# Copying the transposed first norm, the queries and the keys of a cross attention out of PSUM on ScalarE instead of VectorE

**Trace summary.** The page is one execution under the profiler, slowest core; times in us unless marked ns, Lnnn a source line. Parts: engine busy times, 40 slices in busy tenths (PEclk is TensorE's granted clock), DMA queues, the critical chain, the costliest instruction groups (busy, mean ns, idle before and its releaser), DMA issues.

```text
span 117.8 us, 2771 instructions
## 1 busy us (share of the span) xinstructions
PE 108.7 (92%) x878; PEld 87.3 (74%) x878; DVE 90.4 (77%) x357; ACT 66.0 (56%) x148; POOL 43.0 (37%) x92
## 2 busy tenths in 40 slices
PE   5999999999999999996978989999999999999940
PEld 2487665657655867766955688999999999999930
DVE  4867989897289899695668999678899889348772
ACT  4058799656638635786061589944252496332340
POOL 7900069999899869700110700000250003000000
PEclk9999999999999999999999999999999999999995
DMA  3999975829970000000000000000000000100001
GB/s 65 336 406 330 403 235 146 237 78 208 237 275 6 0 8 0 0 0 0 6 0 0 0 0 0 0 3 6 0 0 6 0 3 0 45 0 6 3 0 45
DMA packets 9118, 9.10 MB, mean 77 GB/s; under 512 B 1040, under 2 KB 7184, under 8 KB 8976
## 3 DMA queue, kind: packets, MB, share of 16 engines
q1 hardware_dynamic: 8384, 8.00, 23.0%
q10 hardware_dynamic: 720, 0.93, 2.3%
HBM read 7.39 MB, written 1.54 MB: 76 GB/s over the span
## 4 chain that ended last, share of the span: by engine, by line
PE 79%; DVE 13%; issue 4%; ACT 2%; POOL 1%; DVEq 0%
PE psum L1051 77%; DVE masked L733 2%; DVE after L792 1%; DVE x L764 1%; DVE nm L785 1%; PE psum L1266 1%; PE psum L1220 1%; ACT probsT L497 1%; DVE pair_r L800 1%; POOL rs_ln L369 1%; DVE rsum L741 1%; DVE Vs L671 1%; DVE nm L780 1%; DVE pre L890 1%; DVE stats L754 0%
## 5 line engine op out<-in xcount | busy, mean ns | idle before, releaser
L557 ACT ACTIVATE Q<-psum 128x256 f32<-128x256 f32 x32 | 12.1, 385 | 18.5 <-PE psum L1051 17.7
L733 DVE CUSTOM_DVE_ANT_0 masked<-cf,psum 128x128 bf16<-128x128 f32 x64 | 18.8, 349 | 4.6 <-issue 4.0
L497 ACT ACTIVATE probsT<-psum 128x384 f32<-128x384 f32 x32 | 15.4, 490 | 11.5 <-PE psum L1051 11.1
L1051 PE MATMUL psum<-x_hi,gat_hi 128*128 128x256 f32 x64 | 19.3, 302 | 0.0
L905 DVE TENSOR_TENSOR probsT<-psum,Q 128x256 f32<-128x256 f32 x32 | 13.1, 420 | 7.0 <-PE psum L1051 5.3
L1051 PE MATMUL psum<-x_hi,gat_lo 128*128 128x256 f32 x64 | 17.9, 280 | 0.0
L1051 PE MATMUL psum<-x_lo,gat_hi 128*128 128x256 f32 x64 | 17.9, 279 | 0.0
L368 POOL TENSOR_SCALAR sd<-mv 128x2 f32<-128x2 f32 x5 | 1.1, 221 | 41.9 <-DVE mv L757 31.0
L1051 PE MATMUL psum<-lin_s,probsT 128*128 128x128 f32 x128 | 16.4, 276 | 0.0
L1051 PEld LDWEIGHTS psum<-lin_s,probsT 128*128 128x128 f32 x128 | 15.3, 191 | 0.0
L361 POOL TENSOR_SCALAR_AFFINE_SELECT probsT<-probsT 128x256 f32<-128x256 f32 x32 | 12.2, 413 | 1.4 <-ACT probsT L497 1.1
(11 more groups left out here) (158 smaller groups left out, 220.2 us busy)
## 6 DMA issues: line engine op xcount, KB each, us to landing
after<-gating SPq DMA_DIRECT2D x8, 256.0 KB, 7.4
lin_s<-linear SPq DMA_DIRECT2D x1, 1024.0 KB, 6.3
ctxT_s<-ctxT SPq DMA_DIRECT2D x1, 512.0 KB, 6.4
wx_s<-w_x ACTq DMA_DIRECT2D x1, 512.0 KB, 6.6
cb<-const_b SPq DMA_DIRECT2D x1, 384.0 KB, 6.6
Q<-q_pieces SPq DMA_DIRECT2D x2, 192.0 KB, 3.5
K<-k_pieces SPq DMA_DIRECT2D x2, 192.0 KB, 4.9
cf<-const_f SPq DMA_DIRECT2D x1, 320.0 KB, 4.4
```

The costliest lines, as they stand in the source:

```text
L497: A(probsT[:, m % 8, :], turned_bank(m)[:, 0:BLOCKS * P], ACT.Exp, scale=-1.0).then_inc(S["exp_done"], 1)
L557: A(gl[:, n % 4, :], banks[FBANKS[n % 3]][:, 0:T], ACT.Gelu_apprx_tanh).then_inc(S["gl_done"], 1)
L733: ins = V.tensor_tensor_reduce(out=masked[:, m % 2, cols], in0=mask[:, P * (1 - t):], in1=score_bank(m)[:, cols], scale=-1.0, scalar=-FORB ...
L1051: return nc.tensor.matmul(out, lhsT, rhs, start=start, stop=stop, **kw)
```

**Starting point.**

- time, median of 3 runs: 120.53 us (120.51 to 121.24)
- profiled execution, its own time: 119.61 us
- span of the profiled execution: 117.8 us
- TensorE (PE) busy: 108.7 us, 92%
- VectorE (DVE) busy: 90.4 us, 77%
- ScalarE (ACT) busy: 66.0 us, 56%
- GpSimd (POOL) busy: 43.0 us, 37%
- mean granted TensorE clock: 0.989 of full speed
- chain that ended last: PE 79%, DVE 13%, issue 4%, ACT 2%, POOL 1%

**Reference program.**

```python
x = layernorm(x + self_attention(x))            # 16 heads of 8 channels, causal
# cross attention of x (char) and the context (sub), scale = 1/sqrt(128)
Q_char = x @ Wq_c.T + bq_c
K_char = x @ Wk_c.T + bk_c
V_char = x @ Wv_c.T + bv_c
char2sub = softmax(Q_char @ K_sub.T * scale) @ V_sub
sub2char = interp(softmax(Q_sub @ K_char.T * scale) @ V_char)
gate = sigmoid([char2sub, sub2char] @ Wg.T + bg)
x = layernorm(x + gate * char2sub + (1 - gate) * sub2char)
x = layernorm(x + experts(x))
```

**Patch.** Three copies out of PSUM go from VectorE's list to ScalarE's, for both batches: `x1T`, `QcT` and `KcT`. The query's `(q + b) * scale` becomes `q * scale + b * scale`, with `b * scale` made once at the start by VectorE (`qcbias`). In ScalarE's list the copy of batch 0's `x1T` stands between the exponentials of heads 27 and 28, and that of its queries and keys between head 28 and `v_out(0)`. For batch 1 they stand before and after `gate_of(0)`. TensorE's list is unchanged.

```diff
+        qcbias = sb("qcbias", [P, 1])
...
+            def x1T_out(b):
+                act.wait_ge(S["xt_mm"], b + 1)
+                A(x1T[:, b * T:(b + 1) * T], bk(b, "A")[:, 0:T], ACT.Copy).then_inc(S["xt_done"], 1)
+
+            def qk_out(b):
+                act.wait_ge(S["qkc_mm"], b + 1)
+                c = slice(b * T, (b + 1) * T)
+                A(QcT[:, c], bk(b, "A")[:, 0:T], ACT.Identity, scale=XSCALE, bias=qcbias[:, :])
+                A(KcT[:, c], bk(b, "A")[:, T:2 * T], ACT.Identity, bias=smcol("bk_c")).then_inc(S["qkc_done"], 1)
...
             sums(0)
-            for n in range(20, 29):
+            for n in range(20, 28):
                 exps(n)
+            x1T_out(0)
+            exps(28)
+            qk_out(0)
             v_out(0)
             exps(29)
...
             table(tanh_set)
+            x1T_out(1)
             gate_of(0)
+            qk_out(1)
             v_out(1)
...
+                V.tensor_scalar(qcbias[:, :], smcol("bq_c"), XSCALE, None, ALU.mult)
...
-            def qk_out(b):
-                dve.wait_ge(S["qkc_mm"], b + 1)
-                c = slice(b * T, (b + 1) * T)
-                V.tensor_scalar(QcT[:, c], bk(b, "A")[:, 0:T], smcol("bq_c"), XSCALE, ALU.add, ALU.mult)
-                V.tensor_scalar(KcT[:, c], bk(b, "A")[:, T:2 * T], smcol("bk_c"), None, ALU.add).then_inc(S["qkc_done"], 1)
...
             maxes(27)
-            xT_out(0, 0)
             maxes(28)
             maxes(29)
-            qk_out(0)
             maxes(30)
...
             s2c_out(0)
-            xT_out(0, 1)
             mix(0)
-            qk_out(1)
             norm2_in(0)
```

More of the change, by code:

```diff
@@ L765, in norm_out, with x2T_out @@
                                     ALU.subtract, ALU.mult).then_inc(S[done], 1)
[L767 to L770, removed]
-            def qk_out(b):
-                dve.wait_ge(S["qkc_mm"], b + 1)
-                c = slice(b * T, (b + 1) * T)
-                V.tensor_scalar(QcT[:, c], bk(b, "A")[:, 0:T], smcol("bq_c"), XSCALE, ALU.add, ALU.mult)
-                V.tensor_scalar(KcT[:, c], bk(b, "A")[:, T:2 * T], smcol("bk_c"), None, ALU.add).then_inc(S["qkc_done"], 1)
+            def x2T_out(b):
+                dve.wait_ge(S["x2t_mm"], b + 1)
+                V.tensor_copy(x2T[:, b * T:(b + 1) * T], bk(b, "A")[:, 0:T]).then_inc(S["x2t_done"], 1)
             def max1(t):
@@ L983, in _ @@
             p1_norm(2)
-            xT_out(1, 0)
+            x2T_out(0)
             p1_norm(3)
@@ L1008, in _ @@
             acts_of(10)
-            xT_out(1, 1)
+            x2T_out(1)
             add_expert(3)
```

**Forecast.** The prediction took TensorE as the limit in batch 0 and the experts, and VectorE, busy with the mix, as holding up batch 1's score products: 120.53 + 1.0 - 0.35 = 121.2 us, range 120.6 to 121.8.

**Effect.** Slower: a run takes 0.71% more time than it did.

| | before | after |
|---|---|---|
| time, median of 22 runs side by side | 120.00 us | 120.81 us |
| ratio of the times | | 1.0071, 95% interval 1.0052 to 1.0090 |
| span of the profiled execution | 117.8 us | 118.5 us |
| DVE busy | 90.4 us | 88.3 us |
| ACT busy | 66.0 us | 67.7 us |

The change made the kernel slower by 0.7%: 0.0071 times 120.0 is 0.85 us, with an interval of 0.62 to 1.08 us. The ratio leaves out one of the 22 executions after the change (121.86 us, at a lower granted TensorE clock, 0.98), so it is not exactly the quotient of the two medians.

The account below looks back on a forecast made before the run.

Parts of the forecast that it names:

- a loss of 1.0 us in batch 0: Batch 0, 43 to 49 us: TensorE is the limit, the first score product starts 1.0 us later, passed on to batch 1.
- a smaller gain of 0.35 us in batch 1: Batch 1, 61 to 64 us: ScalarE is free while VectorE is busy with the mix; score products start about 0.35 us earlier.
- The level of 121.2 us: Whole kernel: the forecast time after the change, 120.53 + 1.0 - 0.35 us.
- The forecast idle time of 0.85 us: Batch 0: x1T's copy stands behind head 27's exponential on ScalarE, so TensorE idles about 0.85 us before the queries-and-keys product.
- The copies of queries and keys in batch 0: Batch 0, ScalarE: two copies of about 0.4 us each, only after head 28's exponential ends near 46.7 us.
- the case that the prediction named as faster: Later slack between score products and softmax takes up TensorE's batch 0 stall, batch 1 keeps its gain: 120.2 us.
- an earlier x1T gives nothing: Batch 1: copying x1T earlier gains nothing, since the gate's product stands ahead on TensorE.
- the experts pass the sum on unchanged: Experts behind batch 1: bound by TensorE, they pass on the sum of plus 1.0 and minus 0.35 us.

**Why the prediction was right.**

The prediction had a loss of 1.0 us in batch 0 and a smaller gain of 0.35 us in batch 1, or 0.65 us more in all. Measured were 0.85 us more (ratio 1.0071, interval 1.0052 to 1.0090). Direction and main cause were right; the sizes missed in batch 1 and behind it. The level of 121.2 us started from 120.53 us for the kernel before, which took 120.00 us when measured beside the change (120.81 us), so the difference is what can be compared.

**The main cause: x1T of batch 0 waits for its place in ScalarE's list.** The transpose ends at 43.48 us after the change, but ScalarE takes the copy only behind head 27's exponential, which starts at 44.01. The copy starts at 44.40, and TensorE idles for 0.69 us until it is done. Moving this one copy alone to that place made the kernel slower by a ratio of 1.0069 (interval 1.0045 to 1.0093), nearly the loss of the whole change, though without batch 1's gain. Putting it one place ahead, before that exponential, with all else as in the change, gave 0.9970 (0.9936 to 1.0003), and the product for queries and keys again started 0.91 us after the transpose (0.93 before, 1.76 with the change). The forecast idle time of 0.85 us shows as 0.69 us, while the start of the product slipped by 0.83 us. The Trainium skill, page "PSUM — Partial Sum Buffer", section "Engine vs sequencer instructions", says that the queues of ScalarE and VectorE are strictly first in, first out and that matrix products start in program order; the trace agrees, as ScalarE is idle for 0.68 us up to 44.01, and in the last 0.53 us of it the transpose is finished while its copy waits behind an exponential that isn't ready.

**The engine is not the cause, the place is.** As a copy, ScalarE's is slightly shorter: 0.38 us against VectorE's 0.42 for x1T, and one place earlier in ScalarE's list it holds nothing up, as just said. And with the copy left on VectorE but one place later, behind head 28's maxima, TensorE waited 0.27 us and the first score product came 0.41 us later; the time rose by 0.33% with an interval of 0.9999 to 1.0066, so there the trace shows it and the time only supports it.

**The copies of queries and keys in batch 0, right in size.** The forecast was that they stand behind head 28's exponential and take about 0.4 us each, and that the first score product comes 1.0 us later in all. Measured was 0.99 us (4.37 against 3.38 us from the transpose); 0.84 us of it comes with x1T alone, so these two copies add only 0.15 us. The two copies started 0.36 us apart and each took 0.47 to 0.48. The Trainium skill, page "ScalarE: Activation LUTs", section "What ACT_TABLE_LOAD costs", gives 186 ns + 0.833 ns per element, 93 ns more for a bias read from a tile, and 93 ns of overlap between neighbours: an estimate of 399 and 492 ns for 256 elements, close to the traced 380 and 470 to 480.

**The delay was passed on in full.** Batch 1's transpose came 1.07 us later behind batch 0's (18.15 against 17.08 us), so the case that the prediction named as faster, slack between the score products and the softmax that takes up the stall, did not occur. The 2.1 us of work taken off VectorE over both batches bought nothing in batch 0: head 30's maxima started at 46.42 us instead of 46.00, after 1.51 us of idle time, because the score products that they read came 0.79 us later (45.96 us instead of 45.17).

**Batch 1: one mechanism right, a second one missed.** Forecast was a gain of 0.35 us, because ScalarE is free where VectorE is busy with the mix (its sum takes the end of the product for queries and keys as 62.56 us where 61.41 + 1.13 is 62.54, and writes 63.43 for 63.44, slips of no weight). Measured was 0.52 us (3.61 to 3.09 us from the transpose to the score product), and with batch 1 alone changed the kernel ran at 0.9952 (interval 0.9919 to 0.9984). What failed is the forecast that an earlier x1T gives nothing because the gate's product stands ahead of it on TensorE. Before, x1T was copied at 60.93 us and done at 61.35, just too late for TensorE to run on from the gate's product without a gap: the next product started 0.98 us behind it and took 1.13 us. With x1T on ScalarE these are 0.87 and 1.03. With only batch 1's queries and keys moved, and its x1T left on VectorE, the gain was 0.33 us, close to the forecast 0.35; x1T gave the other 0.18 to 0.19 us.

**Behind batch 1 a loss of 0.2 us was not foreseen.** The forecast was that the experts pass the sum on unchanged. From the first to the last expert products the kernel took 41.78 us after the change, 41.56 before. In the trace of after, VectorE sits idle 0.75 us within batch 1's mix, against 0.40 before:

```profile
80.63 0.43 DVE L821 SCALAR_TENSOR_TENSOR after<-res,arena 128x256 f32<-128x256 f32 x1 [0.40 <-DVE arena L818]
```

```profile
81.46 0.43 DVE L831 SCALAR_TENSOR_TENSOR after<-res,arena 128x256 f32<-128x256 f32 x1 [0.75 <-DVE arena L828]
```

The same 0.75 appears in the run that copied batch 0's x1T ahead of head 27's exponential (41.84 us) and in none of the six other profiles, which have 41.56 to 41.64 us and 0.34 to 0.40 us at this place. What makes it longer was not found: ScalarE's tanh, for which the mix waits, starts 0.11 us behind VectorE's halving before and after. The two kernels with the longer wait are those that took all of these copies off VectorE and so have the same list there; whether that plays a part, no run tested. So 1.07 - 0.51 + 0.22 gives the 0.78 us of the trace, inside the interval of the times, and the forecast 0.65 was near it partly by luck, because the larger gain of batch 1 and this loss partly cancel.

**What to carry to other kernels.**

Work moved to an idle engine is worth its place in that engine's list, not its idle share: look at what stands ahead of it and when that becomes ready. Where the consumer is the limiting engine and has nothing queued in between, each tenth of a microsecond that the copy waits is lost (batch 0 here); where the old engine was the one that was late, the same move is a gain (batch 1). A change made "for both batches" is two changes, and measured apart they went in opposite directions: the gain could be had alone, with a ratio of 0.9952 (interval 0.9919 to 0.9984). Even with batch 0's x1T at the better place in ScalarE's list, moving both batches left the last expert products where they were (68.05 against 68.06 us from the transpose).

**What the runs showed that was not expected.**

Two executions can differ by 1 us ahead of the change. Batch 0's transpose started between 43.07 and 44.23 us in the eight profiles, though nothing ahead of it differs but one small operation. In the latest of them, with batch 1 alone changed, TensorE waited 1.1 us in two waits for the keys of the self attention to come back from memory; the waits of that run, 20 to 40 us:

```profile
PE psum L1066 <- DMA K<-k_pieces: 1.1, 2, 0.7
```

The profile with batch 0 alone changed also had 1.1 us of this wait (its transpose came at 43.88), two others had 0.4 and 0.2 us and four had none, one of which still had its transpose only at 43.74, so this wait is a part of the spread and not all of it. This is why spans of single executions (118.5 us for the batch 1 change alone, which was the fastest by its times) say little here, and distances within one trace and many runs do.

TensorE's products also pay for an operand that comes only just in time. In every trace in which x1T was ready well ahead, the four products for queries and keys took 1.03 us; where they followed at once on the copy, 1.13 us (1.11 in one run). The first two score products of batch 0 show the same: 1.12 us right behind ScalarE's copy of the keys, 1.02 us where the keys had been ready before. Batch 0's delay grew in those runs by another 0.1 us between the first score product and batch 1's transpose.
